# A Flamingo layer on eight cores: LayerNorm in other parts and on another engine, a reordered step list, and unread TensorE products

### What does this kernel compute?

```python
x = x + tanh(g_xattn[0]) * xattn(layernorm(x), ctx, ctx, mask, wq, bq, wk, bk, wv, bv)   # 16 heads of 8, 64 keys, softmax
x = x + tanh(g_ffn[0]) * moe(layernorm(x), ...)

def moe(x):
    router_logits = x @ gate_w.T
    _, sel = lax.top_k(router_logits + expert_bias, 4)             # 4 of 16 experts
    rw = softmax(take_along_axis(router_logits, sel, axis=-1))
    g = zeros((T, 16)).at[arange(T)[:, None], sel].add(rw)
    routed = sum(g[:, e:e + 1] * swiglu(x, w1[e], w2[e], w3[e]) for e in range(16))
    return swiglu(x, sw1, sw2, sw3) + routed                      # silu(x @ w1.T) * (x @ w3.T) @ w2.T
```

### What was edited?

LayerNorm 1's loads, statistics and transposes go by the three parts of PROJ (256, 256 and 512 tokens) instead of two of 512. The normalisation of LayerNorm 2 for the first two quarters goes from ACT (which needs a shift from GpSimd) to DVE, and so do the remainders of two of the sixteen exponential tiles (numbers 5 and 7). The step of small constants is cut into `mask`, `pick`, `ones`, `gate_terms` and `bias_v`, which are placed singly. The q and k transfers have a semaphore for each part. ORDER is new. Thirty `fill` steps of four matmuls (128 x 240 columns, f16) write to unused columns of bank 4 and are read by nobody: 24 before the first FFN products, six behind the last step.

```diff
@@ constants
+LN2_DVE = (0, 1)
+LOW_DVE = (5, 7)
+FILL = 4
@@ ORDER (one list that every engine walks; before, up to the second quarter's scores)
-    ("ln1_stats", 0), ("ln1_scale", 0), ("ln1_stats", 1), ("k_fast", 0), ("xT", 0), ("w_high", 0),
-    ("q_fast", 0), ("w_rest", 0), ("v", 0), ("q_slow", 1), ("small", 0), ("w_high", 1), ("diag", 0),
-    ("scores", 0), ("q_rest", 1), ("w_rest", 1), ("scores", 1), ("max", 0), ("scores", 2), ("max", 1),
...
@@ ORDER (before, around the first FFN product)
-    ("pv", 6), ("pv", 7), ("norm", 3), ("q_stack", 2), ("k_stack", 2), ("w2_load", 0), ("ln2_scale", 0),
-    ("ln2_stats", 1), ("w_rest", 3), ("ln2_scale", 1), ("x2T", 0), ("x2T", 1), ("x2_rest", 0), ("x2_rest", 1),
-    ("logits", 0), ("diag", 2), ("up1", 0), ("router", 0, 0), ("router", 0, 1), ("router", 0, 2),
-    ("router", 0, 3), ("v_split", 2), ("router", 0, 4), ("router", 0, 5), ("up3", 0), ("scores", 8),
...
@@ ORDER (after, from the start to the first FFN products)
+    ("router", 0, 6), ("xT", 0), ("ln1_stats", 0), ("ln1_scale", 0), ("ln1_stats", 1), ("k_fast", 0),
+    ("fill", 0), ("fill", 1), ("ln1_scale", 1), ("mask", 0), ("ln1_stats", 2), ("q_fast", 0), ("fill", 2),
+    ("xT", 1), ("gate_terms", 0), ("ln1_scale", 2), ("w_high", 0), ("q_slow", 1), ("diag", 0), ("xT", 2),
+    ("fill", 3), ("w_rest", 0), ("bias_v", 0), ("scores", 0), ("scores", 1), ("k_slow", 1), ("scores", 2),
+    ("max", 0), ("max", 1), ("scores", 3), ("max", 2), ("v", 0), ("q_rest", 1), ("max", 3), ("k_rest", 1),
+    ("v_sum", 0), ("neg", 0), ("v_split", 0), ("q_slow", 2), ("fill", 4), ("fill", 5), ("maxT", 0), ("v", 1),
+    ("q_rest", 2), ("v_sum", 1), ("k_slow", 2), ("v_split", 1), ("st", 0), ("q_stack", 1), ("k_rest", 2),
+    ("pick", 0), ("ones", 0), ("diag", 1), ("fill", 6), ("fill", 7), ("st", 1), ("st", 2), ("k_stack", 1),
+    ("fill", 8), ("st", 3), ("q_stack", 2), ("scores", 4), ("w_high", 1), ("scores", 5), ("max", 4),
+    ("fill", 9), ("k_stack", 2), ("scores", 6), ("max", 5), ("scores", 7), ("max", 6), ("pv", 0), ("max", 7),
+    ("pv", 1), ("pv", 2), ("neg", 1), ("maxT", 1), ("norm", 0), ("pv", 3), ("v", 2), ("diag", 2), ("fill", 10),
+    ("v_sum", 2), ("w2_load", 0), ("norm", 1), ("st", 4), ("scores", 8), ("st", 5), ("max", 8), ("scores", 9),
+    ("scores", 10), ("max", 9), ("st", 6), ("max", 10), ("st", 7), ("low", 5), ("scores", 11), ("fill", 11),
+    ("diag", 3), ("fill", 12), ("scores", 12), ("w_high", 2), ("max", 11), ("scores", 13), ("max", 12),
+    ("scores", 14), ("v_split", 2), ("neg", 2), ("low", 7), ("pv", 4), ("pv", 5), ("w_high", 3), ("max", 13),
+    ("pv", 6), ("norm", 2), ("pv", 7), ("scores", 15), ("norm", 3), ("fill", 13), ("fill", 14), ("max", 14),
+    ("fill", 15), ("ln2_stats", 0), ("maxT", 2), ("fill", 16), ("fill", 17), ("max", 15), ("fill", 18),
+    ("fill", 19), ("ln2_stats", 1), ("fill", 20), ("st", 8), ("neg", 3), ("fill", 21), ("fill", 22),
+    ("ln2_scale", 0), ("maxT", 3), ("ln2_scale", 1), ("x2T", 0), ("x2T", 1), ("x2_rest", 0), ("w_rest", 1),
+    ("st", 9), ("st", 10), ("x2_rest", 1), ("fill", 23), ("logits", 0), ("st", 11), ("router", 0, 0),
+    ("pv", 8), ("router", 0, 1), ("router", 0, 2), ("router", 0, 3), ("router", 0, 4), ("norm", 4), ("st", 12),
+    ("router", 0, 5), ("up3", 0), ("st", 13), ("pv", 9), ("up1", 0), ("up1", 1), ("pv", 10), ("pv", 11),
...
+    ("down", 30), ("down", 31), ("down", 32), ("out", 0), ("down", 33), ("y", 1), ("out", 1), ("fill", 24),
+    ("fill", 25), ("fill", 26), ("fill", 27), ("fill", 28), ("fill", 29),
@@ semaphores: one for each part instead of one counted through
-        d_q_scr, d_q, d_k_scr, d_k = sem("d_q_scr"), sem("d_q"), sem("d_k_scr"), sem("d_k")
+        d_q_scr, d_q, d_k_scr, d_k = (sems(n, len(PROJ)) for n in ("d_q_scr", "d_q", "d_k_scr", "d_k"))
...
+        def lows_ready(eng, count):
+            after(eng, p_lo, sum(i not in LOW_DVE for i in range(count)))
+            after(eng, p_lo_dve, sum(i in LOW_DVE for i in range(count)))
@@ SyncE
-                sp.dma_start(x_s[:, tile_slice(CHUNKS[i]), :], x_t[:, tile_slice(CHUNKS[i]), :]).then_inc(d_x[i], 16)
+                sp.dma_start(x_s[:, tile_slice(PROJ[i]), :], x_t[:, tile_slice(PROJ[i]), :]).then_inc(d_x[i], 16)
...
+            load_x(1)
             load_ctx(1)
-            load_x(1)
+            load_x(2)
@@ TensorE
+            def borrow(i):
+                if i in frees:
+                    pe.wait_ge(*frees[i])
+                return bank[i]
...
-                    for i, t in enumerate(tiles(CHUNKS[n])):
+                    for i, t in enumerate(tiles(PROJ[n])):
                         last = pe.transpose(dst[:, i * 128:(i + 1) * 128], xn[:, t, :], ident)
...
+                if step == "fill":
+                    spare = borrow(O)[:, 272:512].rearrange("p (a c) -> p a c", a=2)
+                    pe.wait_ge(c_id16, 1)
+                    for _ in range(FILL):
+                        pe.matmul(spare, id16[:, :], id16[:, 0:120].unsqueeze(1).to_broadcast([128, 2, 120]),
+                                  start=True, stop=True)
...
-                    pe.wait_ge(p_lo, n + 1)
+                    lows_ready(pe, n + 1)
@@ ScalarE
-                if step == "ln2_scale":
+                if step == "ln2_scale" and n not in LN2_DVE:
@@ VectorE
-            def normalise(part):
-                dve.wait_ge(ln_rs, n_ln[0])
+            def normalise(which, part, src, dst, done):
+                dve.wait_ge(ln_rs, ln_at[which, part])
                 for t in tiles(part):
-                    last = dve.tensor_scalar(xn[:, t, :], x_s[:, t, :], mv[:, 0, t, 0:1], rs[:, 0, t:t + 1],
+                    last = dve.tensor_scalar(dst[:, t, :], src[:, t, :], mv[:, which, t, 0:1], rs[:, which, t:t + 1],
                                              ALU.subtract, ALU.mult)
...
+                if step == "low" and n in LOW_DVE:
+                    dve.wait_ge(p_exp, n + 1)
+                    after(dve, pv_mm, n + 1 - RING)
+                    dve.tensor_tensor(prob_l[n % RING][:, :], prob[n % RING][:, :], prob_h[n % RING][:, :],
+                                      ALU.subtract).then_inc(p_lo_dve, 1)
...
+                    if n not in LN2_DVE:
+                        dve.tensor_scalar(neg_mean[:, ts], mv[:, 1, ts, 0], -1.0, None, ALU.mult).then_inc(ln_neg, 1)
+                if step == "ln2_scale" and n in LN2_DVE:
+                    dve.wait_ge(xT_t, proj_of(n) + 1)
+                    normalise(1, (n, n + 1), x1, x2, ln2_x2[n])
@@ GpSimd
+                    if n in LN2_DVE:
+                        continue
...
-                if step == "st":
+                if step == "st" and n not in LOW_DVE:
```

More of the change, by code:

```diff
@@ L63 @@
 ORDER = [
-    ("ln1_stats", 0), ("ln1_scale", 0), ("ln1_stats", 1), ("k_fast", 0), ("xT", 0), ("w_high", 0),
-    ("q_fast", 0), ("w_rest", 0), ("v", 0), ("q_slow", 1), ("small", 0), ("w_high", 1), ("diag", 0),
-    ("scores", 0), ("q_rest", 1), ("w_rest", 1), ("scores", 1), ("max", 0), ("scores", 2), ("max", 1),
-    ("scores", 3), ("max", 2), ("w_high", 2), ("k_slow", 1), ("max", 3), ("ln1_scale", 1), ("neg", 0),
-    ("maxT", 0), ("w_rest", 2), ("k_rest", 1), ("v_sum", 0), ("v", 1), ("v_sum", 1), ("v_split", 0),
@@ L82 @@
-    ("max", 13), ("up1", 5), ("max", 14), ("scores", 15), ("max", 15), ("neg", 3), ("up3", 4), ("st", 8),
[3 rows of a table removed]
[L86 to L89, removed]
@@ L90 @@
-    ("up3", 9), ("up3", 10), ("logits", 1), ("up1", 10), ("down", 6), ("down", 7), ("down", 8), ("up1", 11),
-    ("up1", 12), ("router", 1, 5), ("gexp", 1), ("router", 1, 6), ("router", 1, 7), ("up3", 11), ("up3", 12),
[3 rows of a table removed]
-    ("up3", 21), ("down", 14), ("down", 15), ("down", 16), ("y", 0), ("down", 17), ("down", 18), ("down", 19),
[4 rows of a table removed]
-    ("up3", 33), ("down", 29), ("down", 30), ("down", 31), ("down", 32), ("down", 33), ("y", 1), ("out", 1),
+    ("router", 0, 6), ("xT", 0), ("ln1_stats", 0), ("ln1_scale", 0), ("ln1_stats", 1), ("k_fast", 0),
@@ L101 @@
+    ("spread", 2), ("up1", 4), ("spread", 3), ("spread", 4), ("pv", 15), ("down", 1), ("down", 2),
[3 rows of a table added]
+    ("up1", 10), ("router", 1, 1), ("router", 1, 2), ("spread", 7), ("router", 1, 3), ("router", 1, 4),
+    ("router", 1, 5), ("up3", 9), ("up3", 10), ("gexp", 1), ("down", 6), ("down", 7), ("up1", 11),
[9 rows of a table added]
+    ("down", 30), ("down", 31), ("down", 32), ("out", 0), ("down", 33), ("y", 1), ("out", 1), ("fill", 24),
+    ("fill", 25), ("fill", 26), ("fill", 27), ("fill", 28), ("fill", 29),
 ]
@@ L231, in build @@
             sem(n) for n in ("d_pack_a", "d_pack_b", "d_mask", "d_mask_scr", "d_mask_k"))
-        d_x, d_ctx, d_out = sems("d_x", len(CHUNKS)), sems("d_ctx", len(PROJ)), sem("d_out")
+        d_x, d_ctx, d_out = sems("d_x", len(PROJ)), sems("d_ctx", len(PROJ)), sem("d_out")
         d_w1, d_w3, d_w2 = sems("d_w1_", len(PIECES)), sems("d_w3_", len(PIECES)), sem("d_w2")
```

(71 more changed lines are left out.)

### Where does the old version spend its time?

The page is one execution under the profiler, slowest core; times in us unless marked ns, Lnnn a source line. Parts: engine busy times, 40 slices in busy tenths (PEclk is TensorE's granted clock), DMA queues, the critical chain, the costliest instruction groups (busy, mean ns, idle before and its releaser), DMA issues.

```text
span 163.6 us, 2448 instructions; the slowest of 8 cores (160.0 to 163.6 us)
## 1 busy us (share of the span) xinstructions
PE 129.7 (79%) x763; PEld 83.3 (51%) x763; DVE 88.6 (54%) x260; ACT 72.8 (45%) x135; POOL 90.1 (55%) x91
## 2 busy tenths in 40 slices
PE   5258403668777239988999999999999999999991
PEld 2045203343635127665556677557686467757630
DVE  0237899836749538997425765984153113414401
ACT  3027730169346263983989963214333223404101
POOL 8624593046629570536399894519572655944520
PEclk9999955555559755997899999999999999999999
DMA  3992460040003283000004992000999999101002
GB/s 85 193 281 76 117 242 5 27 132 0 4 6 132 48 260 157 0 4 6 2 12 20 155 253 92 0 0 8 116 108 107 205 153 286 57 0 37 27 0 64
DMA packets 10605, 14.22 MB, mean 87 GB/s; under 512 B 1082, under 2 KB 6202, under 8 KB 10466
## 3 DMA queue, kind: packets, MB, share of 16 engines
q1 hardware_dynamic: 10042, 13.27, 36.5%
q10 hardware_dynamic: 552, 0.82, 2.2%
HBM read 12.64 MB, written 1.38 MB: 86 GB/s over the span
## 4 chain that ended last, share of the span: by engine, by line
PE 58%; DVE 16%; issue 7%; DMA 6%; ACT 5%; POOL 4%; SPq 2%; ACTq 1%; POOLq 0%
PE bank L434 18%; PE bank L448 10%; PE bank L449 9%; PE bank L450 9%; DMA x_s<-in_x 6%; DVE q_diag L843 4%; POOL probs_l L969 3%; PE bank L525 3%; PE bank L508 2%; DVE row_max L864 2%; ACT v_h L617 2%; PE bank L481 1%; DVE x L883 1%; DVE q_stack L823 1%; SPq L339 1%
## 5 line engine op out<-in xcount | busy, mean ns | idle before, releaser
L986 POOL TENSOR_TENSOR gated_hid<-hid,gate_b 128x512 f32<-128x512 f32 x32 | 40.8, 1287 | 34.1 <-DVE hid L908 21.4
L908 DVE TENSOR_TENSOR hid<-silu,bank 128x512 f32<-128x512 f32 x32 | 21.8, 685 | 30.3 <-PE bank L450 23.2
L687 ACT ACTIVATE silu<-bank 128x512 f32<-128x512 f32 x34 | 20.2, 598 | 38.0 <-DVE hid L908 21.5
L448 PE MATMUL bank<-x_h,w_h 128*128 128x512 f32 x68 | 32.4, 476 | 0.5 <-DVE hid L908 0.4
L434 PE MATMUL bank<-gated_hid,w_s 128*128 128x512 f32 x68 | 31.8, 597 | 0.0
L449 PE MATMUL bank<-x_h,w_l 128*128 128x512 f32 x68 | 27.7, 407 | 0.0
L450 PE MATMUL bank<-x_l,w_h 128*128 128x512 f32 x68 | 27.5, 405 | 0.0
L969 POOL TENSOR_TENSOR probs_l<-probs,probs_h 128x512 f16<-128x512 f32 x16 | 18.1, 1157 | 2.5 <-ACT probs_h L651 2.5
L434 PEld LDWEIGHTS bank<-gated_hid,w_s 128*128 128x128 f32 x68 | 12.5, 189 | 11.2 <-issue 8.8
L448 PEld LDWEIGHTS bank<-x_h,w_h 128*128 128x128 f32 x68 | 13.3, 196 | 6.3 <-issue 4.1
L508 PE MATMUL bank<-k_stack,q_diag 98*128 98x64 f16 x128 | 7.8, 223 | 9.6 <-DVE q_diag L843 8.7
(11 more groups left out here) (119 smaller groups left out, 189.4 us busy)
## 6 DMA issues: line engine op xcount, KB each, us to landing
gate_b<-gate_scr SPq DMA_DIRECT2D x4, 1024.0 KB, 17.1
gate_b<-gate_scr SPq DMA_DIRECT2D x2, 768.0 KB, 16.1
w_s<-in_w2T SPq DMA_DIRECT2D x1, 1088.0 KB, 7.2
gate_b<-in_w1T SPq DMA_DIRECT2D x2, 320.0 KB, 6.8
gate_b<-in_w3T SPq DMA_DIRECT2D x2, 320.0 KB, 7.1
x_s<-in_x SPq DMA_DIRECT2D x2, 256.0 KB, 8.0
gate_b<-gate_scr SPq DMA_DIRECT2D x1, 512.0 KB, 7.3
out_dram<-x_s SPq DMA_DIRECT2D x4, 128.0 KB, 1.9
```

The costliest lines, as they stand in the source:

```text
L448: pe.matmul(dst[:, :], hi[:, w, :], x2_h[:, at], start=True, stop=False)
L687: act.activation(silu[n % 2][:, :], bank[h_bank(n, 0)][:, :], ACT.Silu).then_inc(f_silu, 1)
L908: dve.tensor_tensor(dst[:, :], silu[n % 2][:, :], bank[h_bank(n, 1)][:, :], ALU.mult).then_inc(f_hid, 1)
L986: pool.tensor_tensor(gated_hid[n % GATED][:, :], hid[n % 2][:, :], gate_b[:, e, :], ALU.mult).then_inc(f_gated, 1)
```

### How fast was the old version?

| what | value |
|---|---|
| time, median of 3 (range) | 165.18 us (164.74 to 165.81) |
| the profiled execution's own time | 165.41 us |
| its span (slowest core; all cores 160.0 to 163.6) | 163.6 us |
| busy: PE / DVE / ACT / POOL | 129.7 / 88.6 / 72.8 / 90.1 us |
| chain that ended last, by engine | PE 58%, DVE 16%, issue 7%, DMA 6%, ACT 5%, POOL 4% |
| PE instructions | 763 |

### What was predicted before the run?

The prediction took a chain over DVE, ACT, GpSimd and DMAs to lead until about 80 us, then full TensorE to bound the kernel. Sum: 165.2 - 3 - 5 + 1 - 2 + 4 - 2 = 158 us, range 152 to 165.

### Faster or slower?

New time over old: 1.0294, so slower.

The kernel with the change takes 170.09 us (169.02 to 170.97, 6 runs) against 165.70 us before in the same comparison: ratio 1.0294, 95% interval 1.0246 to 1.0341. It is slower by about 4.4 us where 7 us faster had been forecast. Each ratio here compares only the fast runs of both kernels, as every kernel here also has some slower ones, so it can differ a little from the quotient of the two medians. The profiled execution took 170.1 us, its span is 168.2 us (before 163.6); the cores lie between 165.3 and 168.2 us.

The account below looks back on a forecast made before the run.

Parts of the forecast that it names:

- TensorE full from about 80 us: From about 80 us TensorE is full at full clock, so the end comes that much work after the FFN starts.
- Opening: Before the first q_diag: statistics start sooner with two tiles per load, and some constants move behind q_diag; 3 us off.
- Clock: Unread products in TensorE's waits raise its clock: about 7 us on the chain halve, 8 us lose 1.7 less; 5 off.
- late products: In TensorE's gaps: an unread product that is late for its gap costs something; 1 us on.
- the stretch at 0.79: TensorE from 72 us, granted clock 0.79: its 8 us were to lose 1.7 us less with unread products.
- LayerNorm 2 on DVE: At LayerNorm 2 ACT waits 5.3 us for GpSimd's shift; the DVE form needs no shift; 2 us off.
- Quarters 3 and 4 ahead of the FFN: Eight score blocks, maxima and two q_diag before the first FFN product: 4 us on, 2 us off in the stretch behind.
- The strongest way to the other side: Added blocks don't fit DVE's gaps, pushing the first FFN product back 12 us instead of 4: 166 us; slower chance 0.15.

### Why was the prediction wrong?

The main cause is the new step list, fills included. With LayerNorm 2's scaling and the two remainders on their old engines in both kernels (DVE's added parts off), the old list takes 165.28 us (0.9997 of before) and the new one 171.93 us (1.0387): 3.9%, and nothing else differs. But the two parts of the change can't simply be added, as four kernels show:

| | old list, no fills | new list with fills |
|---|---|---|
| DVE's added parts off | 165.28 us | 171.93 us |
| DVE's added parts on | 168.22 us | 170.09 us (the change) |

The added parts give 1.8 us back under the new list; under the old one they cost 2.9 us (ratio 1.015 against 0.9997; the two intervals just touch). So with these parts on, the old list brings back only 1.9 us, and the 4.4 us go only when both are undone. LayerNorm 1 in three parts neither costs nor gains anything that shows. How much of the list's 6.7 us is due to the fills was not measured with the parts off; with them on it is about 1.0 us, not resolved.

The list's marks in the traces: DVE is busy 15.41 of the 16 us from 48 to 64 where it had been 10.74, the first FFN product comes at 72.76 us instead of 62.48, the transpose of the gates (the weights of the experts, which the router computes on DVE) at 84.30 instead of 69.07, and TensorE is busy 1.77 of the 4 us from 80 to 84 where it had been full. On the other cores it is busy 1.26 to 2.94 us there, before 3.63 to 4.00. But such a mark isn't yet time lost. For six kernels, the median time and, from the trace of the slowest core, the marks and the rest of the span, in us:

| kernel | time | first FFN product | gates' transpose | first product to end of span |
|---|---|---|---|---|
| before | 165.70 | 62.48 | 69.07 | 101.1 |
| old list, DVE's parts off | 165.28 | 63.12 | 69.86 | 100.1 |
| old list, DVE's parts on | 168.22 | 64.88 | 71.46 | 100.3 |
| the change without fills, from the logits on in the old order | 168.71 | 65.02 | 72.46 | 101.5 |
| the change without fills | 169.08 | 73.77 | 84.53 | 93.2 |
| the change | 170.09 | 72.76 | 84.30 | 95.4 |

Putting the list from the logits on back into the old order, quarters 3 and 4 behind the first router, brings the first product 8.8 us and the gates 12.1 us forward, and the stretch behind gets 8.3 us longer: the time stays. That kernel also had two weight remainders early and lost 1.4 us where a third stood ahead of LayerNorm 2, so up to about 2 us for the early quarters 3 and 4 stay open. What it loses against before (2.9 us of span) lies nearly all ahead of its first FFN product, 2.5 us late; quarter 2's scores were already 2.1 us late there (41.44 us for 39.38).

Which single move in the list costs the time was only partly found. Three edits to the changed kernel, each alone, took 1.0 us (no fills: 169.08, not resolved), 1.8 us (quarter 2's transfers ahead of those of quarters 3 and 4: 168.30, resolved) and 1.6 us (two weight remainders off the router's stretch: 168.48, not resolved) off 170.09. Only the second is shown. That the three add up to the 4.4 us is no proof; they weren't tried together.

Point by point:

- TensorE full from about 80 us, so that the end comes that much work after the FFN has got going. From 120 us it is right: both kernels are busy 30.00 of 30 us. In the changed kernel the stretch from 80 to 84 is not full. And the work behind the first product is no constant: it was 95.4 us for 101.1.
- Opening, 3 us off. This step failed: the gain did not last. The first q_diag did end 4.0 us sooner (22.73 for 26.76), but not by the early statistics, which under the old list left q_diag at 22.50 us and 4.24 us long. It was GpSimd's second and third weight remainders (before at 19.36 and 22.77 us) that had moved away; gate_hl fell from 1.51 to 0.17 us, q_diag from 4.22 to 1.66. Then SyncE, which issues in order, stood waiting for the rows of quarters 3 and 4 before it sent quarter 2's; quarter 2's k_stack landed at 41.1 us, and its scores were 2.0 us late.
- Clock, 5 us off and 1 us on for late products. This step failed: no gain shows. The fills raised the clock of 64 to 80 us from 0.54 to 0.95, where the kernel before had 0.85, and the kernel without them was, if anything, 1.0 us faster. That a faster product wins nothing where the next wait is for DVE is the likely reason. (The forecast's 1.7 us for the stretch at 0.79 also took its whole 8 us; TensorE was busy 6.63 of them, which gives 1.4.)
- LayerNorm 2 on DVE, 2 us off. Under the new list 1.8 us, but together with the two remainders; the scaling alone was not tried. It isn't a property of the step either: with a weight remainder on GpSimd beside it the same scaling took 2.43 us, and under the old list both parts together cost 2.9 us.
- Quarters 3 and 4 ahead of the FFN, 4 us on and 2 us off behind. Both terms were too small: 10.3 us on at the first FFN product and 5.7 us off behind in the change as a whole, 8.8 on and 8.3 off where this part of the list is set apart. I counted DVE's idle time over the whole stage, but the added maxima and q_diag lie in the 16 us before LayerNorm 2, where only 5.3 us were idle. Their net, 0.5 us there, is not above the forecast's 2.
- So the steps that failed are the opening and the clock, 7 us net in the forecast, of which nothing is seen at the end: the first was lost again at SyncE's queue (1.8 us come back when quarter 2's transfers go first), the second shows no gain (169.08 us without fills). What else the new list costs stays open.
- The strongest way to the other side, a first FFN product 12 us later and 166 us, had a chance of 0.15. It saw the late product (10.3 us measured) and the direction. Its time was too low, as the gains set against it weren't there, and the late product is not borne out as the cause: with it 8.8 us earlier the time was nearly the same (168.71 us for 169.08).

The slow steps beside GpSimd look like waits for a lock rather than a shared rate. The Trainium skill ("SBUF — State Buffer", section "SBUF: two separate sides") says that GpSimd shares a pair of ports with VectorE as an exclusive lock, held for a whole instruction; of VectorE's instructions it concerns those in a two-port mode, and those with two SBUF inputs where GpSimd's reads SBUF. The traces here agree: q_diag, which reads and writes SBUF, took 1.66 us with GpSimd idle and up to 4.99 us beside it, and the router's last steps ended about when an instruction of GpSimd did, while row_max, a reduction from PSUM, has a mean of 686 ns in both kernels. The Trainium skill ("Perfetto Trace Analysis", section "Optimizing Scalar/DVE Operations") warns that moving work between GpSimd and VectorE might not help for that reason. Here the moved parts helped by 1.8 us under one list, and under the other the kernel with them took 168.22 us against 165.28.

### What carries over to other kernels?

In an in-order list, price a moved step by the idle time of its engine between the two waits that it now lies between, not by idle time of the stage; and follow each early gain to the next queue that must pass it on, SyncE's too. A milestone that comes later is a loss only if the work behind it hasn't shrunk by as much: hold it against the time from there to the end. Ask what the filled engine waits for at last (here the gates) before paying for its clock. And when a step moves on GpSimd, list what DVE does beside it at the old and the new place: an experiment can be spoiled by that as easily as a kernel.

### What did the runs show of the hardware?

- Unread products (the fills) do hold the granted clock: 0.95 with them and 0.54 without from 64 to 80 us of one core, that is mostly the 2.4 GHz level in place of mostly 1.2. From 80 to 84 us TensorE then waited for the gates, and on four of the eight cores, where it had been busy 1.26 to 1.81 us of the 4, the clock of 84 to 88 us fell to between 0.58 and 0.77; on two more, busy 1.27 and 1.46 us, it stayed at 1.00. Without fills it had been busy 2.74 to 4.00 us, and the clock stayed at 1.00 on all eight.
- A group of four such products took 0.57 us at the upper level and 0.99 us at the lower. The six groups at the end, 2.62 us, ran beside the output transfer and ended before the span did.
- A DVE step of 0.18 us (neg_max, 128 x 32) took 1.28 us beside a GpSimd instruction of 1.33 us, both in the kernel before: next to a busy GpSimd a small step can take as long as one of GpSimd's instructions (1.15 to 1.6 us here).
